# First stage of an eight-block model: VectorE makes every weighting and product that GpSimd shared in before

## The chip, the cores and the metric

The kernel runs on the 8 cores of one Trainium2 chip. Every core holds its own 256 rows of the activations (16 sequences times 16 tokens of the 128) and goes through the whole model for them, as one launch, without exchanging anything with the others. The metric is device microseconds of the slowest core. A core has TensorE (PE, with its weight loads PEld), VectorE (DVE), ScalarE (ACT), GpSimd (POOL) and SyncE (SP), which here only issues DMAs.

## The reference, cut to what matters

Eight blocks stand one behind the other, each added to the activations `x` with a gate of its own. The change touches the first, a recurrence over time per channel (`_wkv`), whose keys are the layer norm of `x` and whose values are the context:

```
def step(carry, kv_t):
    aa, bb, pp = carry
    kt, vt = kv_t
    ww = u + kt
    q = jnp.maximum(pp, ww)
    e1, e2 = jnp.exp(pp - q), jnp.exp(ww - q)
    y_t = (e1 * aa + e2 * vt) / (e1 * bb + e2)
    ...                       # aa, bb decay by exp(w) and take in exp(k) * v and exp(k)
x = x + tanh(g_xattn[0]) * wkv(time_decay, time_first, layernorm(x), ctx)
x = x + tanh(g_ffn[0]) * fp8_matmul(layernorm(x), input2)
...                           # retention, experts, channel attention, gated, causal attention, 1.58 bit
```

## The kernel before, in words

**Stage one (`wkv_phase`).** A core needs, for its 16 tokens of each sequence, the state that all earlier tokens left. It therefore loads the rows of all 16 sequences (`xs`, 128 tokens on the partitions, 16 x 256 columns) in four loads of 4 sequences, normalizes them, and has ScalarE take `e = exp(k)` for each sequence (L378). Each `e` is then weighted with `lag`, the decay that a token's share has suffered by the time the core's own tokens begin (`weigh`, L329, one instruction of 128x256 for each sequence), and multiplied with the values (`times_v`, L336, one instruction of 128x1024 for a group of 4 sequences). TensorE sums both over the tokens with a selecting matrix (`state_b` for the weights, `state_a` for the products, L551): `sums[0]` is the start of `bb`, `sums[1]` that of `aa`. ScalarE copies each from PSUM (L389, L402), TensorE transposes each (L558).

**The own tokens.** TensorE transposes the core's own normalized rows (`own_rows`, L544), ScalarE takes their exponentials `e1` and `e2` (L386, L387), and `num = e2 * v` and `e1v = e1 * v` are formed (L422, L423). VectorE scales the start of `bb` (L511), scans over the tokens of all sequences (L517 into `sb`), adds `e2` (L522), takes reciprocals (L525, L529) and scans the numerators (L517 into `sa`). The quotients are transposed (L596) and added to `x` (L185). A barrier of all engines ends the stage.

**Who does what.** Each engine has its own list in program order, and there is no planner: semaphores alone tie the lists. Four sets of names decide the split. `LAG_OF_POOL = (0, 1)` gives the weighting of groups 0 and 1 to GpSimd, `V_OF_POOL = (2,)` the product of group 2; `DVE_ORDER` is the order of VectorE's share: product 0, weighting 2, product 1, weighting 3, product 3. VectorE enters that list only when it has finished the statistics of all 16 sequences and of its own rows. GpSimd enters its list as soon as the first exponentials are there. TensorE takes weights 0, weights 1, the own rows, products 0, weights 2, products 1, weights 3, products 3, products 2, in this order; the transposition of `sums[0]` stands behind the first two sequences of products 3. Ahead of weights 0, behind the last transposition of the states and at the end of the stage stand `keep_busy` calls, matmuls of ones whose result nobody reads.

**Other work in the stage.** Behind its shares GpSimd makes `num` and `e1v`, issues the load of `ca_sel` (512 KB, a selecting matrix that the fifth block reads, L425), adds keys for that block (`keys`, L429, two halves of 128x1024; the first half waits for ScalarE's two key parts, which ScalarE makes behind the copy of `sums[0]`), and takes part in the numerators (L436, L439). VectorE puts the rounding of the second block's weights to fp8 (L499, L169 to L172, two multiplications of factors, L502 and L504) between its share and the scan. SyncE issues all other loads of the stage at its start, in the order: sequences of group 0 and 1, constants, groups 2 and 3, the own rows, the values in two halves, `late` (fp8 weights and own values), keys, and the weights of later blocks.

Of the kernel before, what the change touches and what calls it, by code (L numbers as in the profile page):

```python
# [17 lines left out]
CH = C // P  # L18
# [12 lines left out]
ALU = mybir.AluOpType  # L31
# [172 lines left out]
LOADS = 4  # L204
BL = B // LOADS
SEQ = TO + 1
# [5 lines left out]
def parts_of(pack, widths):  # L212

    ends = [sum(widths[:n + 1]) for n in range(len(widths))]
    return [pack[:, end - width:end] for end, width in zip(ends, widths)]
# [15 lines left out]
def wkv_phase(nc, ctx, a, g):  # L231
# [12 lines left out]
    w_in, vt = parts_of(late, LATE_WIDTHS)  # L244
# [4 lines left out]
    vt = vt.rearrange("p (h b t) -> p h b t", h=CH, b=B)  # L249
# [7 lines left out]
    e1 = ph.sb("e1", [P, CH, B, SEQ])  # L257
    e1v = ph.sb("e1v", [P, CH, B, SEQ])
    e2 = ph.sb("e2", [P, CH, B, TO])
    sa = ph.sb("sa", [P, CH, B, SEQ])  # L260
    sb = ph.sb("sb", [P, CH, B, SEQ])
    num = ph.sb("num", [P, CH, B, TO])
# [15 lines left out]
    late_loaded = ph.sem("late_loaded")  # L278
# [4 lines left out]
    lag_ready = ph.sem("lag_ready")  # L283
# [15 lines left out]
    e12_ready = ph.sem("e12_ready")  # L299
# [7 lines left out]
    terms_ready = ph.sem("terms_ready")  # L307
# [5 lines left out]
    first_y_ready = ph.sem("first_y_ready")  # L313
    kst_ready = ph.sem("kst_ready")

    LAG_OF_POOL, V_OF_POOL = (0, 1), (2,)

    def rows(n):
        return slice(n * BL, (n + 1) * BL)

    def count(groups, n, of_pool):

        return sum((m in groups) == of_pool for m in range(n + 1))

    def weigh(engine, eng, n, of_pool):

        for b in range(n * BL, (n + 1) * BL):
            eng.wait_ge(e_ready, b + 1)
            engine.tensor_tensor(e[:, b], e[:, b], lag[:], ALU.mult).then_inc(eb_by[of_pool], 1)  # L329

    def times_v(engine, eng, n, of_pool):

        by = n in LAG_OF_POOL
        eng.wait_ge(eb_by[by], BL * count(LAG_OF_POOL, n, by))
        eng.wait_ge(v_loaded[n // 2], 16)
        engine.tensor_tensor(xs[:, rows(n)], e[:, rows(n)], g.v[:, rows(n)], ALU.mult).then_inc(ev_by[of_pool], 1)  # L336

    DVE_ORDER = ((0, times_v), (2, weigh), (1, times_v), (3, weigh), (3, times_v))

    with nc.Block(no_gpsimd_drain=True) as block:  # L340
        @block.sync
        def _(sp):
            def load_rows(n):
                sp.dma_start(xs[:, rows(n)], a["x_all"][rows(n)].rearrange("b t c -> t b c")).then_inc(x_loaded[n], 16)

            load_rows(0)
            load_rows(1)
            sp.dma_start(pack[:], a["consts"]).then_inc(pack_loaded, 16)
            load_rows(2)
            load_rows(3)  # L350
            sp.dma_start(g.x[:], a["x_own"].rearrange("n p c -> p n c")).then_inc(own_loaded, 16)
            for n in range(2):
                half = slice(n * B // 2, (n + 1) * B // 2)
                sp.dma_start(g.v[:, half], a["ctx"][half].rearrange("b t c -> t b c")).then_inc(v_loaded[n], 16)
            sp.dma_start(late[:], a["late"]).then_inc(late_loaded, 16)
            sp.dma_start(kin[:], a["ca_k"].rearrange("n p g c -> p n g c")).then_inc(kv_loaded, 16)
            sp.dma_start(g.va[:], a["ca_v"]).then_inc(g.va_loaded, 16)
            sp.dma_start(g.ret_pack[:], a["ret_pack"]).then_inc(g.ret_loaded, 16)
            sp.dma_start(g.vt[:], a["ctx_t"].rearrange("h p w -> p h w")).then_inc(g.vt_loaded, 16)
            for n in range(RAW // 2):  # L360
                load_experts(sp, a, g, n)
# [49 lines left out]
        @block.gpsimd  # L411
        def _(pool):
            nc.gpsimd.memset(g.ones_bf[:], 1.0).then_inc(ones_ready, 1)
            nc.gpsimd.memset(decay[:], 1.0).then_inc(decay_ready, 1)
            pool.wait_ge(lag_ready, 1)
            for n in LAG_OF_POOL:
                weigh(nc.gpsimd, pool, n, True)
            for n in V_OF_POOL:
                times_v(nc.gpsimd, pool, n, True)
            pool.wait_ge(late_loaded, 16)  # L420
            pool.wait_ge(e12_ready, 1 + 2 * CH)
            nc.gpsimd.tensor_tensor(num[:], e2[:], vt, ALU.mult).then_inc(terms_ready, 1)  # L422
            nc.gpsimd.tensor_tensor(e1v[:, :, :, 1:SEQ], e1[:, :, :, 1:SEQ], vt, ALU.mult).then_inc(terms_ready, 1)  # L423

            nc.gpsimd.dma_start(g.ca_sel[:], a["ca_sel"]).then_inc(g.ca_sel_loaded, 16)  # L425

            def keys(b):
                pool.wait_ge(key_parts, 2 * (b + 1))
                nc.gpsimd.tensor_tensor(g.kst[:, b], kin[:, b], khi[:, b], ALU.add).then_inc(kst_ready, 1)  # L429

            keys(0)

            pool.wait_ge(first_added, 1)
            for h in range(CH):
                pool.wait_ge(scanned, h + 1)
                nc.gpsimd.tensor_tensor(num[:, h], num[:, h], sa[:, h, :, 0:TO], ALU.add).then_inc(num_ready, 1)  # L436
            pool.wait_ge(num_ready, 1)
            pool.wait_ge(inv_ready, 1)
            nc.gpsimd.tensor_tensor(num[:, 0], num[:, 0], e2[:, 0], ALU.mult).then_inc(first_y_ready, 1)  # L439
            keys(1)  # L440
            pool.wait_ge(kst_ready, NT)

        @block.vector
        def _(dve):
# [48 lines left out]
            dve.wait_ge(lag_ready, 1)  # L493
            for engine_group, work in DVE_ORDER:
                work(nc.vector, dve, engine_group, False)
            dve.wait_ge(late_loaded, 16)
            const.on(nc.vector.tensor_scalar(first_v[:], vt[:, :, :, 0], first, None, ALU.mult))

            const(nc.vector.tensor_scalar(w_in, w_in, scales[:, 1:2], None, ALU.mult))  # L499
            for rounding in e4m3_steps(nc, g.fp8_wq[:], w_in, w_power):  # L500
# [1650 lines left out]
def program(nc, a, out):  # L2151
    g = Shared()
    g.out = out
    with ExitStack() as outer:
# [21 lines left out]
        with ExitStack() as ahead:  # L2176
            ph = Phase(nc, ahead, "ahead")
            g.moe_raw = ph.sb("moe_raw", [P, RAW, 3 * C])
            g.moe_loaded = [ph.sem(f"moe_loaded{n}") for n in range(RAW // 2)]
            g.ret_pack = ph.sb("ret_pack", [P, sum(RET_WIDTHS)])  # L2180
            g.ret_loaded = ph.sem("ret_loaded")
            for phase in (wkv_phase, fp8_phase):
                with ExitStack() as inner:
                    phase(nc, inner, a, g)
            with ExitStack() as ctx:
                ph = Phase(nc, ctx, "experts")
                g.high = ph.sb("high", [P, RING, 3 * C], F32R)
                g.low = ph.sb("low", [P, RING, 3 * C], F32R)
                g.sel = ph.sb("sel", [CR, MOE_TILES * P], F32R)
                g.gate_w = ph.sb("gate_w", [P, CH, NE])  # L2190
                g.gate_w_loaded = ph.sem("gate_w_loaded")
                g.sel_loaded = ph.sem("sel_loaded")
                with ExitStack() as inner:
                    retention_phase(nc, inner, a, g)
                g.xh = ph.sb("xh", [P, CH, ROWS], F32R)
                g.xl = ph.sb("xl", [P, CH, ROWS], F32R)
                g.cbt = ph.sb("cbt", [CR, ROWS], F32R)
                with ExitStack() as inner:
                    gated_phase(nc, inner, a, g, "moe", MOE_TILES, 5, True)
# [168 lines left out]
```

## Time and profile before

| what | us |
| --- | --- |
| median of 3 runs, lowest, highest | 313.72, 311.89, 335.23 |
| the profiled execution | 312.7 |
| its span on core 7, the slowest of 308.8 to 310.7 | 310.7 |
| TensorE busy in that span | 250.0 (80%) |
| VectorE busy | 207.2 (67%) |
| ScalarE busy | 131.4 (42%) |
| GpSimd busy | 99.0 (32%) |
| stage one, up to VectorE's first instruction of stage two | 50.1 |

The span is the time from the first to the last instruction of a core. The profiled execution took 2.0 us more than the span of its slowest core. All positions in time below are us from the start of that span. Stage one is the first sixth of the run. An instruction that waits for a resource inside its engine is shown as a long instruction, not as idle time, so durations of like instructions have to be held beside each other.

### The profile page before, as it was taken

To read this page: it belongs to the slowest core of one execution; us is meant where nothing else is said; L and a number is where in the kernel's file an instruction comes from. 1 tells how busy PE (TensorE), PEld (TensorE's weight loads), DVE (VectorE), ACT (ScalarE), POOL (GpSimd) and SP (SyncE) were. 2 spreads that over 40 slices of the span, in tenths; PEclk is the share of its full clock that TensorE was granted. 3 is DMA by queue.
4 is the path that set the end of the run, shared out by engine and by line. 5 is a ranking of instruction groups with operands and counts; after the bars stand their busy time and mean duration, and the time that the engine had idled before them with its cause. 6 is when DMAs were issued, how large, how long until landed. Compare 5 with 4: busy or idle time off the path is not lost. (4 is left out here: it accounts for less than half of the span.)

```text
span 310.7 us, 6472 instructions; the slowest of 8 cores (308.8 to 310.7 us)
## 1 busy us (share of the span) xinstructions
PE 250.0 (80%) x2524; PEld 213.3 (69%) x2524; DVE 207.2 (67%) x572; ACT 131.4 (42%) x264; POOL 99.0 (32%) x93
## 2 busy tenths in 40 slices
PE   0278739659998999999999888887599869998774
PEld 0223338558997989999998876544498768987462
DVE  1799997850736626754555777872785749878793
ACT  1445420200601416555642335664276745991521
POOL 1157432320680003988870100000260093003350
PEclk9999998959999999999999999999999999999995
DMA  6999990270053000355000550000390160000000
GB/s 160 265 322 320 332 316 26 31 190 3 3 203 103 3 0 2 108 198 190 16 0 2 155 169 2 4 2 0 107 300 3 29 209 1 3 0 2 0 2 34
DMA packets 12365, 29.63 MB, mean 95 GB/s; under 512 B 1118, under 2 KB 6254, under 8 KB 11502
## 3 DMA queue, kind: packets, MB, share of 16 engines
q1 hardware_dynamic: 12096, 27.83, 28.2%
q0 software_dynamic: 240, 1.40, 2.1%
q8 instruction: 20, 0.33, 0.4%
q14 instruction: 9, 0.07, 0.1%
HBM read 28.96 MB, written 0.26 MB: 94 GB/s over the span
## 5 line engine op out<-in xcount | busy, mean ns | idle before, releaser
L1168 POOL TENSOR_TENSOR experts_low<-ahead_moe_raw,experts_high 128x768 fp32r<-128x768 f32 x18 | 35.1, 1961 | 34.9 <-ACT experts_high L1132 34.8
L1057 POOL TENSOR_TENSOR swi_x_low<-swi_w_swi_raw,swi_x_high 128x768 fp32r<-128x768 f32 x3 | 6.8, 2288 | 52.2 <-ACT swi_x_high L1051 52.2
L1405 DVE TENSOR_REDUCE ca_neg_max<-ca_ps_m 128x2 fp32r<-128x512 f32 x32 | 20.6, 684 | 4.4 <-PE ca_ps_m L1501 4.4
L1467 ACT ACTIVATE ca_prob<-ca_ps_s 128x512 f32<-128x512 f32 x32 | 16.5, 602 | 9.0 <-PE ca_ps_s L1522 8.3
L820 POOL TENSOR_TENSOR experts_low<-ahead_moe_raw,experts_high 128x768 fp32r<-128x768 f32 x8 | 14.8, 1883 | 16.9 <-ACT experts_high L802 16.9
L1206 DVE TENSOR_TENSOR moe_hid_l<-moe_hid,moe_hid_h 128x512 fp32r<-128x512 f32 x13 | 14.2, 1095 | 8.9 <-ACT moe_hid_h L1155 8.9
L194 PE MATMUL wkv_ps_free<-all_ones_bf 128*128 128x128 bf16 x100 | 7.7, 249 | 13.7 <-DVE wkv_shift L456 13.7
L194 PE MATMUL ret_ps_bank<-all_ones_bf 128*128 128x128 bf16 x204 | 18.4, 226 | 0.0
L1180 DVE TENSOR_TENSOR moe_silu<-moe_silu,moe_ps_u 128x512 f32<-128x512 f32 x13 | 8.9, 687 | 14.1 <-ACT moe_silu L1138 14.1
L194 PEld LDWEIGHTS wkv_ps_free<-all_ones_bf 128*128 128x128 bf16 x100 | 7.2, 113 | 13.8 <-issue 13.7
L1241 PE MATMUL moe_ps_g<-experts_xh,experts_high 128*128 128x256 f32 x52 | 15.1, 290 | 1.8 <-POOL experts_low L1168 1.1
L194 PEld LDWEIGHTS ret_ps_bank<-all_ones_bf 128*128 128x128 bf16 x204 | 15.7, 115 | 0.4
L1132 ACT CAST experts_high<-ahead_moe_raw 128x768 fp32r<-128x768 f32 x18 | 14.9, 829 | 1.1 <-PE moe_ps_y L1264 1.1
L1264 PE MATMUL moe_ps_y<-experts_high,moe_hid_h 128*128 128x256 f32 x52 | 14.8, 285 | 0.5 <-DVE moe_hid_l L1206 0.5
L1786 ACT ACTIVATE causal_prob<-causal_ps_s,causal_neg 128x128 f32<-128x128 f32 x32 | 11.3, 377 | 8.8 <-DVE causal_neg L1729 8.8
L1241 PE MATMUL moe_ps_u<-experts_xl,experts_high 128*128 128x256 f32 x52 | 14.7, 283 | 0.0
L1241 PE MATMUL moe_ps_u<-experts_xh,experts_high 128*128 128x256 f32 x52 | 14.7, 283 | 0.0
L1241 PE MATMUL moe_ps_g<-experts_xh,experts_low 128*128 128x256 f32 x52 | 14.7, 283 | 0.0
L1241 PE MATMUL moe_ps_u<-experts_xh,experts_low 128*128 128x256 f32 x52 | 14.7, 283 | 0.0
L1264 PE MATMUL moe_ps_y<-experts_low,moe_hid_h 128*128 128x256 f32 x52 | 14.7, 283 | 0.0
L1264 PE MATMUL moe_ps_y<-experts_high,moe_hid_l 128*128 128x256 f32 x52 | 14.7, 283 | 0.0
L1241 PE MATMUL moe_ps_g<-experts_xl,experts_high 128*128 128x256 f32 x52 | 14.7, 283 | 0.0
(389 smaller groups left out, 784.0 us busy)
## 6 DMA issues: line engine op xcount, KB each, us to landing
ahead_moe_raw<-in_moe_w SPq DMA_DIRECT2D x13, 768.0 KB, 5.6
swi_w_swi_raw<-in_swi_w SPq DMA_DIRECT2D x1, 2304.0 KB, 11.0
wkv_xs<-in_x_all SPq DMA_DIRECT2D x4, 512.0 KB, 8.5
all_v<-in_ctx SPq DMA_DIRECT2D x2, 1024.0 KB, 16.6
all_vt<-in_ctx_t SPq DMA_DIRECT2D x1, 2048.0 KB, 22.5
wkv_kin<-in_ca_k SPq DMA_DIRECT2D x1, 1024.0 KB, 12.5
ahead_ret_pack<-in_ret_pack SPq DMA_DIRECT2D x1, 1024.0 KB, 15.2
last_bit_raw<-in_bit_gate_w SPq DMA_DIRECT2D x1, 1024.0 KB, 7.7
```

The costliest lines, as they stand in the source:

```text
L194: nc.tensor.matmul(bank[:, 0:P], g.ones_bf[:], g.ones_bf[:], start=True, stop=True)
L820: nc.gpsimd.tensor_tensor(g.low[:, t % RING], g.moe_raw[:, t % RAW], g.high[:, t % RING], ALU.subtract).then_inc(w_low, 1)
L1057: nc.gpsimd.tensor_tensor(g.low[:, t], g.swi_raw[:, t], g.high[:, t], ALU.subtract).then_inc(self.even_low, 1)
L1132: nc.scalar.copy(g.high[:, t % ring], g.moe_raw[:, t % RAW]).then_inc(high_ready, 1)
L1168: nc.gpsimd.tensor_tensor(g.low[:, t % ring], g.moe_raw[:, t % RAW], g.high[:, t % ring], ALU.subtract).then_inc(low_ready, 1)
L1180: nc.vector.tensor_tensor(silu[:, p % 2], silu[:, p % 2], ps_u[p % 2][:], ALU.mult).then_inc(prod_ready, 1)
L1206: nc.vector.tensor_tensor(hid_l[:, p % 2], hid[:, p % 2], hid_h[:, p % 2], ALU.subtract).then_inc(hid_l_ready, 1)
L1241: ins = nc.tensor.matmul(dst[:, cols], wt[:, t % ring, at], xt[:, h], start=(m == 0), stop=(m == 3 * CH - 1))
L1264: ins = nc.tensor.matmul(ps_y[:, r], ht[:, p % 2, at], wt[:, t % ring, 2 * C:3 * C], start=(t == 0 and m == 0 and r == 0), stop=(t == tile ...
L1405: nc.vector.tensor_reduce(neg_max[:, u % 2, :, m, MAXROW:MAXROW + 1], ps_m[(NBLK * u + m) % 3][:], AX.X, ALU.max, negate=True).then_inc(ma ...
L1467: nc.scalar.activation(prob[:, u % 3, m], ps_s[e % 3][:], ACT.Exp).then_inc(s_taken, 1)
L1786: nc.scalar.activation(prob[:, n % 2, i], ps_s[n % 2][:, i], ACT.Exp, bias=neg[:, u:u + 1], accum_out=total[:, u:u + 1]).then_inc(prob_rea ...
```

## The change

GpSimd's two tuples become empty, VectorE takes each group's weighting and product one after the other (group 0, 1, 2, 3), and the two products with the own values move from GpSimd to VectorE, behind `first_v`, in exchanged order. The wait of VectorE for the own exponentials (`e12_ready`) now stands ahead of them. GpSimd keeps its two memsets, the issue of `ca_sel`'s load, both halves of the keys and its part in the numerators. TensorE's order is as before.

```
-    LAG_OF_POOL, V_OF_POOL = (0, 1), (2,)
+    LAG_OF_POOL, V_OF_POOL = (), ()
...
-    DVE_ORDER = ((0, times_v), (2, weigh), (1, times_v), (3, weigh), (3, times_v))
+    DVE_ORDER = tuple((n, work) for n in range(LOADS) for work in (weigh, times_v))
...
             nc.gpsimd.memset(decay[:], 1.0).then_inc(decay_ready, 1)
-            pool.wait_ge(lag_ready, 1)
-            for n in LAG_OF_POOL:
-                weigh(nc.gpsimd, pool, n, True)
-            for n in V_OF_POOL:
-                times_v(nc.gpsimd, pool, n, True)
-            pool.wait_ge(late_loaded, 16)
-            pool.wait_ge(e12_ready, 1 + 2 * CH)
-            nc.gpsimd.tensor_tensor(num[:], e2[:], vt, ALU.mult).then_inc(terms_ready, 1)
-            nc.gpsimd.tensor_tensor(e1v[:, :, :, 1:SEQ], e1[:, :, :, 1:SEQ], vt, ALU.mult).then_inc(terms_ready, 1)
 
             nc.gpsimd.dma_start(g.ca_sel[:], a["ca_sel"]).then_inc(g.ca_sel_loaded, 16)
...
             const.on(nc.vector.tensor_scalar(first_v[:], vt[:, :, :, 0], first, None, ALU.mult))
+            dve.wait_ge(e12_ready, 1 + 2 * CH)
+            nc.vector.tensor_tensor(e1v[:, :, :, 1:SEQ], e1[:, :, :, 1:SEQ], vt, ALU.mult).then_inc(terms_ready, 1)
+            nc.vector.tensor_tensor(num[:], e2[:], vt, ALU.mult).then_inc(terms_ready, 1)
 
             const(nc.vector.tensor_scalar(w_in, w_in, scales[:, 1:2], None, ALU.mult))
```

## Rows read from the trace of the kernel before

**Rows 1.** The page's head and the timeline where stage two begins.

```profile
span 310.7 us, 6472 instructions; the slowest of 8 cores (308.8 to 310.7 us)
...
50.11 0.25 DVE L111 BATCH_NORM_AGGREGATE fp_mean_var<-all_stats 128x2 f32<-128x6 f32 x2 [0.61 <-PEq L340]
```

**Rows 2.** Timeline, VectorE's share of the first stage: start, us, idle before it.

```profile
22.73 1.19 DVE L336 TENSOR_TENSOR wkv_xs<-wkv_e,all_v 128x1024 f32<-128x1024 f32 x1
...
23.84 1.43 DVE L329 TENSOR_TENSOR wkv_e<-wkv_e,wkv_lag 128x256 f32<-128x256 f32 x4
...
25.17 1.22 DVE L336 TENSOR_TENSOR wkv_xs<-wkv_e,all_v 128x1024 f32<-128x1024 f32 x1
25.34 3.26 POOL L336 TENSOR_TENSOR wkv_xs<-wkv_e,all_v 128x1024 f32<-128x1024 f32 x1 [5.43 <-DVE wkv_e L329]
...
26.31 5.64 DVE L329 TENSOR_TENSOR wkv_e<-wkv_e,wkv_lag 128x256 f32<-128x256 f32 x4
...
31.99 1.22 DVE L336 TENSOR_TENSOR wkv_xs<-wkv_e,all_v 128x1024 f32<-128x1024 f32 x1
```

**Rows 3.** Timeline from the first copy of sums to the second scan.

```profile
32.74 0.36 ACT L389 COPY wkv_sums<-wkv_ps_sum 16x256 f32<-16x256 f32 x1 [5.01 <-PE wkv_ps_sum L551]
...
35.43 2.33 POOL L429 TENSOR_TENSOR all_kst<-wkv_kin,wkv_khi 128x1024 fp32r<-128x1024 f32 x1 [3.36 <-ACT wkv_kin L397]
35.45 2.87 DVE L172 TENSOR_TENSOR all_fp_wq<-wkv_late,wkv_sa 128x512 bf16<-128x512 f32 x1
...
38.84 0.39 DVE L511 TENSOR_SCALAR wkv_e<-wkv_ps_state,wkv_ch 128x16 f32<-128x16 f32 x2
39.26 1.34 DVE L517 TENSOR_TENSOR_SCAN wkv_sb<-wkv_decay,wkv_e 128x272 f32<-128x272 f32 x2
...
40.64 0.69 DVE L522 TENSOR_TENSOR wkv_e<-wkv_e,wkv_sb 128x512 f32<-128x512 f32 x1
...
43.32 1.28 DVE L517 TENSOR_TENSOR_SCAN wkv_sa<-wkv_decay,wkv_e1v 128x272 f32<-128x272 f32 x2
```

**Rows 4.** Timeline, TensorE's state sums, then the groups of L551 from 13 to 19.

```profile
15.50 5.33 PE L551 MATMUL wkv_ps_sum<-wkv_e,wkv_pack 128*16 128x256 f32 x16
...
22.60 0.67 PE L544 MATMUL wkv_ps_k<-all_ident,wkv_num 128*128 128x128 f32 x4 [1.77 <-DVE wkv_num L489]
...
25.71 1.89 PE L551 MATMUL wkv_ps_sum<-wkv_e,wkv_pack 128*16 128x256 f32 x8
...
27.44 1.89 PE L551 MATMUL wkv_ps_sum<-wkv_xs,wkv_pack 128*16 128x256 f32 x8
...
L551 PE MATMUL wkv_ps_sum<-wkv_e,wkv_pack 128*16 128x256 f32 x9 | 3.8, 608 | 0.0
```

**Rows 5.** Stretches: length, busy us of each engine, PEclk, DMA share, GB/s.

```profile
41.90:46.40 4.50, 0.00 (x0) 0.00 (x0) 4.47 (x5) 0.00 (x0) 2.27 (x4) 0.99 0.92 311
46.40:49.65 3.25, 2.79 (x20) 2.50 (x20) 1.83 (x5) 0.00 (x0) 2.51 (x1) 0.50 0.16 62
...
62.70:65.40 2.70, 0.01 (x1) 0.01 (x1) 2.66 (x13) 0.00 (x0) 1.05 (x1) 0.62 0.84 206
65.40:70.07 4.67, 4.67 (x25) 4.22 (x26) 1.02 (x4) 0.59 (x1) 0.00 (x0) 0.50 0.73 198
```

**Rows 6.** Timeline, VectorE's statistics of the loads and what they wait for.

```profile
9.05 1.40 DVE L451 BATCH_NORM_STATS2 wkv_stats<-wkv_xs 128x6 f32<-128x256 f32 x4 [1.05 <-DMA wkv_xs<-in_x_all]
...
15.40 1.41 DVE L451 BATCH_NORM_STATS2 wkv_stats<-wkv_xs 128x6 f32<-128x256 f32 x4 [0.52 <-DMA wkv_xs<-in_x_all]
```

**Rows 7.** DMA: a queue's share of 31:42, the load's time to landing, two stretches.

```profile
q0 software_dynamic: 144, 0.52, 17.0%
...
all_ca_sel<-in_ca_sel POOLq DMA_DIRECT2D x1, 512.0 KB, 9.7
...
3.00:11.00 8.00, 0.00 (x0) 0.00 (x0) 3.32 (x16) 0.91 (x6) 0.00 (x0) 1.00 1.02 284
11.00:15.00 4.00, 1.30 (x13) 1.33 (x14) 3.63 (x23) 1.80 (x4) 0.66 (x1) 1.00 0.80 194
```

## The prediction

> **What bounds the kernel now.** I read the page first, for the span, 310.7 us, and what lies around it: the profiled execution took 312.7 us, so 2.0 more; the median of the three runs shown is 313.72, 1.0 above this execution. The change touches the first sixth of the span, so the busy shares of the whole say nothing of it; and the page's chain of waits covers only the last stage. I therefore read the timeline from 0 to 50 us. Stage two starts on VectorE at 50.11, behind a barrier of all engines [rows 1], and what stage one loses or gains goes through to the end.
>
> Backwards from there: the quotients need the second scan (43.32), this the reciprocal, this L522, this the first scan (39.26), this L511 at 38.84 [rows 3]. VectorE has no idle time between 22.73 and that point, though ScalarE could copy the sums of all weights at 32.74. So VectorE's list bounds stage one. But part of it is no work. Four weightings of 128x256 begun at 23.84 take 1.33 us up to the next instruction, 0.33 each; the same four begun at 26.31 take 5.68, up to 31.99, and beside them lie GpSimd's three products with two SBUF inputs, from 25.34 on [rows 2]. L172 takes 2.87 us beside the 2.33 of GpSimd's keys, where a VectorE product of the same 128x512 takes 0.69 [rows 3]. Each time the VectorE instruction ends some 0.56 us after GpSimd's ends (35.43 + 2.33 = 37.76; 35.45 + 2.87 = 38.32). The two engines take turns, one whole instruction at a time.
>
> **VectorE's list, item by item.** Before: 22.73 to 38.84, 16.11 us.
> - The stretched weighting of group 3 loses 5.68 - 1.33 = 4.35.
> - L172 loses 2.87 - 0.69 = 2.18, provided that GpSimd's keys come later; they do (below).
> - Eight weightings come in: 8 x 0.333 = 2.66. The product of group 2 comes in: the step from 25.17 to 26.31, 1.14 [rows 2].
> - `e1v` and `num` come in, 128x512 with two inputs: 2 x 0.69 = 1.38, as L522 [rows 3].
> - The new wait for the own exponentials holds back the fp8 steps and L511 behind it. It costs nothing if they are there by 32.8 (below).
>
> Sum 16.11 - 4.35 - 2.18 + 2.66 + 1.14 + 1.38 = 14.76, so L511 could begin at 37.5, 1.3 earlier. The seven GpSimd items removed (11.6 us of its time) gain nothing beyond the two stretches.
>
> **TensorE's list** is what becomes late. Before, weights 0 and 1 were summed from 15.50 to 20.83 [rows 4], behind GpSimd's weightings. Now the first weighting ends at 23.15, and TensorE is idle from 15.56 to 23.2. All eight groups have to follow. A group is 1.73 us (25.71 to 27.44), the own rows 0.5 [rows 4]. After an idle stretch of this length the clock is down: it fell to 0.50 at 46.4 after idling since 41.87 and was back only at 49.65; another time half clock lasted from 65.4 to 70.07 under full load [rows 5]. So at the lower of the two levels, 1.2 GHz, TensorE works for 2.8 to 4.7 us; the first sums of before, with 608 ns for a matmul that otherwise takes 379, show that the time may be 5.2 us (13.7 to 18.9), although PEclk reads 1.00 there [rows 4]. I take 4. There a group costs 3.4 (eight at 0.43). Then weights 0 end at 26.6, weights 1 at 28.6, own rows 29.1, products 0, weights 2, products 1, weights 3 with 1.73 each at 36.0; with the drain X = 36.2 for the sum of all weights (before 32.7). With 2.8 us X is 35.5, with 5.2 it is 36.8. VectorE's weightings of group 3 end at 31.6, so TensorE is the later one. The own exponentials follow the own rows by some 1.7 us: 30.9, ahead of 32.8. The state needs two sequences of products 3 (0.9) and its transposition (0.3) more, X + 1.2 = 37.4: level with VectorE's 37.5.
>
> **GpSimd's keys** follow the copy by 2.69 (32.74 to 35.43) [rows 3]: now X + 2.72 = 38.9. VectorE scans from 37.9 to 39.3, two inputs each. GpSimd gets its turn at 39.3, holds 2.33, to 41.6, and L522 ends 0.56 behind it, at 42.2; before it ended at 41.33. So the stall leaves L172 and falls on L522, and stage one ends **0.9 later**. The bounds: with X 36.8, 1.3 later; without a collision 1.3 earlier. I take the collision, since L172's row is exactly this pair. The second state has no part in it: it is ready at X + 5.0, 41.2, and the second scan needs it at 44.2.
>
> **The load of `ca_sel`** moves most of all. It stood behind all of GpSimd's shares and was issued at 31.29; nothing holds it now, and it is issued at 1.4, behind the memsets. It costs the 16 DMA engines 17.0% of 11 us = 1.87 us [rows 7]. Between 3 and 11 us these are full (share 1.02), and VectorE waits there for rows: 1.05 us ahead of 9.05, 0.52 ahead of 15.40 [rows 6]. From 11 to 15 the share is 0.80, which could absorb 0.8 [rows 7]. The second load's delay passes whole, since between 9.05 and 13.48 all steps hang on it; the fourth load's passes less what was absorbed. Bounds: 0 if the rows go first, 1.87 if all of it goes ahead. I take **1.4**: of 1.87, the part that falls ahead of the second load and is not absorbed, the mean of 1.07 and 1.87 rounded down. The loads behind (values, `late`, keys) shift too, but have 3 us and more. No other queue is passed: SyncE's list is unchanged.
>
> One more step: TensorE would idle 3 us, not 4.9, ahead of the last transpositions; were the clock still up, they would cost 0.67 instead of 1.09, a gain of 0.4 [rows 4]. I take nothing, as the clock once fell after 2.3 us (idle from 61.1, and a mean of 0.62 from 62.7 to 65.4 puts the fall at 63.35) [rows 5].
>
> **Sum.** 312.7 + 0.9 + 1.4 = **315.0**, 1.3 above the median shown.
>
> **Rivals.** *A, the load is hidden.* GpSimd's queue took 9.7 us for 512 KB beside the other queue, a thin share [rows 7]; so rows may go mostly first and the gap at 11 to 15 takes the rest. Against it: the engines are full up to 11. Time 312.7 + 0.9 = 313.6.
>
> *B, no collision, load hidden (faster).* If X is later or earlier than L522 by 2 us, the keys meet a one-input instruction (the reciprocal, 1.75 us). VectorE's 1.3 is kept: 311.4. Against it: X ties both to each other.
>
> *C, slower.* The loads of rows are made of small pieces and the one of `ca_sel` of large ones. If the two queues alternate, rows get half of the engines during the 9.7 us to landing and lose 4.85 us: 312.7 + 0.9 + 4.85 = 318.4. It decides if the second load lands after 13 instead of 9.05. The engine time of 1.87 speaks against it.
>
> *D, all of it ahead of the rows.* Nine of the 144 pieces fall to each engine; taken in one turn, the load puts the full 1.87 ahead of the second load of rows: 312.7 + 0.9 + 1.87 = 315.5. For it: only the first rows are under way at 2.3. Against it: 9.7 us to landing in the trace, where one turn would be short. The Trainium skill ("DMA: Bandwidth & Descriptors", the part on arbitration) says that an engine goes round its queues a whole packet at a time, typically 9 to 17 descriptors; this load would be one packet for each engine, so by that rule the sum would be D's.
>
> On the position of that load the Trainium skill ("SBUF — State Buffer", the box on GpSimd-issued DMAs) has a rule too: descriptors of a GpSimd load cannot be written while VectorE runs in a two-port mode. No row here shows it; by it the load would start without delay at 1.4, where VectorE is idle, which speaks against A.
>
> **How the numbers follow.** Forecast 0.45, A 0.2, B 0.12, C 0.08, D 0.1, something in later stages 0.05. The range 311.4 to 317.2 reaches from B over the forecast to its upper bounds together (312.7 + 1.3 + 1.87 = 315.9) and 1.3 for the distance between this execution and a median; C lies outside. A change of 2% is 6.3 us, about what a measurement of this kernel can tell from no change; no case reaches it, only C with a later stage's stall could (0.04), and a gain of that size would need nearly half of VectorE's list (0.02). So within 2%: 0.94.
>
> **What would show it.** The statistics of groups 1 and 3 should begin about 1.4 later (10.4 and 16.8); the issue of `ca_sel` at 1.4. VectorE's sixteen weightings should take 0.33 each. TensorE's first eight L551 should show some 600 ns. The keys should begin beside the scans, and L522 or a scan should last over 2 us, L172 0.69. Wrong if the second load lands at 9.05 as before, if L522 takes 0.69, or if VectorE idles ahead of L511 by more than 0.5 us (then TensorE is the bound).

## The result, and the profile after

The changed kernel takes 314.68 us (median of 15 executions) against 313.06 for the kernel before: ratio 1.0058, 95% interval 1.0041 to 1.0075. The forecast was 315.0, 1.0041 times the median known then. Measured against 2% that is no change, but its interval excludes 1, so it is a loss, of 1.8 us (0.58%). Of the executions, those in which a die's cores show a lower clock and the time is over 1.5% longer (one of the 15 here, 332.17 us) are left out of every ratio and mean below.

The page's head and its groups of engines, the rows that answer to [rows 1] and to the table:

```profile
span 314.2 us, 6471 instructions; the slowest of 8 cores (308.6 to 314.2 us)
PE 251.6 (80%) x2524; PEld 215.3 (69%) x2524; DVE 206.9 (66%) x583; ACT 131.8 (42%) x264; POOL 87.2 (28%) x82
```

GpSimd lost 11.8 us of work, and VectorE, which took all of it over, is busy for 206.9 instead of 207.2 us (core 5 here, core 7 before): what it took over is no longer than the waits, counted as busy, that went. The second thing to see is the spread, 308.6 to 314.2 where it was 308.8 to 310.7. So two numbers are kept for each kernel below: **M**, the span averaged over the eight cores and all executions compared, and **E**, how far the slowest core lies above that average in a mean execution. Before: M 309.6, E 1.0. After: M 310.7 (0.2 either way), E 2.0 (0.3). About half of the loss is work of every core, half is that the slowest core stands out more. M and E of the kernel before come from its executions beside the experiments; beside the changed kernel it was some 0.2 us slower in the mean (312.9 for 312.7), which goes with the two parts adding up to 2.1 and not to 1.8. Differences of M to the changed kernel below some 0.3 us are therefore not told apart.

The timeline of the changed kernel's slowest core (5), its early load and the statistics that wait for rows, against [rows 6]:

```profile
1.37 0.79 POOL L416 DMA_DIRECT2D all_ca_sel<-in_ca_sel  x1
...
9.13 1.41 DVE L442 BATCH_NORM_STATS2 wkv_stats<-wkv_xs 128x6 f32<-128x256 f32 x4 [0.97 <-DMA wkv_xs<-in_x_all]
...
14.08 1.41 DVE L442 BATCH_NORM_STATS2 wkv_stats<-wkv_xs 128x6 f32<-128x256 f32 x4 [0.45 <-DMA wkv_xs<-in_x_all]
...
17.32 1.40 DVE L442 BATCH_NORM_STATS2 wkv_stats<-wkv_xs 128x6 f32<-128x256 f32 x4 [1.83 <-DMA wkv_xs<-in_x_all]
```

The second load is where it was (9.05 before); the third and the fourth are late, the fourth by 1.9 us (15.40 before). The same core, from the first sums to the second scan, against [rows 3, 4]:

```profile
23.97 6.31 PE L545 MATMUL wkv_ps_sum<-wkv_e,wkv_pack 128*16 128x256 f32 x16 [8.32 <-DVE wkv_e L329]
...
37.42 0.69 DVE L172 TENSOR_TENSOR all_fp_wq<-wkv_late,wkv_sa 128x512 bf16<-128x512 f32 x1
...
39.06 0.39 DVE L505 TENSOR_SCALAR wkv_e<-wkv_ps_state,wkv_ch 128x16 f32<-128x16 f32 x2 [0.43 <-PE wkv_ps_state L552]
39.48 1.34 DVE L511 TENSOR_TENSOR_SCAN wkv_sb<-wkv_decay,wkv_e 128x272 f32<-128x272 f32 x2
40.60 2.36 POOL L420 TENSOR_TENSOR all_kst<-wkv_kin,wkv_khi 128x1024 fp32r<-128x1024 f32 x1 [38.45 <-ACT wkv_kin L397]
40.85 2.66 DVE L516 TENSOR_TENSOR wkv_e<-wkv_e,wkv_sb 128x512 f32<-128x512 f32 x1
...
45.50 1.27 DVE L511 TENSOR_TENSOR_SCAN wkv_sa<-wkv_decay,wkv_e1v 128x272 f32<-128x272 f32 x2
```

L172 is down to 0.69, and L516 (L522 before) is up from 0.69 to 2.66: the stall has moved, and the two scans are 6.02 us apart instead of 4.06. On seven cores it is this pair; on core 4 the keys start inside the scans, which take 3.49 for 1.34.

The next table has the mean of the eight cores in one profiled execution, in us, for each stretch on VectorE (worked out from the timelines). The two shifts are the instructions that write `wkv_shift` (L456 before, L447 after): the first ends the statistics of groups 0 and 1, the second those of groups 2 and 3, and ScalarE's exponentials start behind each.

| stretch | before | after | after, range |
| --- | --- | --- | --- |
| start to the first shift | 12.85 | 13.21 | |
| first to second shift | 8.55 | 7.89 | 6.81 to 9.58 |
| second shift to the state's scaling (L511 before, L505 after) | 16.80 | 16.01 | 15.88 to 16.31 |
| first scan to second scan | 4.06 | 6.05 | 6.02 to 6.21 |
| second scan to stage two | 6.77 | 6.55 | 6.33 to 6.80 |
| stage two | 9.28 | 9.64 | 8.94 to 11.00 |
| stage three to the end | 250.75 | 251.34 | |

Stage one as a whole is 0.7 us longer (50.13 for 49.45, with 0.42 between scaling and first scan in both); the other 0.95 us by which this execution's mean is longer lie in stage two (0.36) and behind it (0.59).

Two things stood in no term of the prediction's sum. First, on cores whose rows come in time the two shifts are 6.81 us apart instead of 8.43: the timeline of before, while GpSimd weights groups 0 and 1,

```profile
18.44 0.90 DVE L484 TENSOR_SCALAR wkv_decay<-wkv_decay,wkv_ch 128x272 f32<-128x272 f32 x1
19.25 0.69 DVE L148 TENSOR_SCALAR wkv_rstd<-wkv_root 128x10 int32<-128x10 int32 x1
19.86 0.35 DVE L485 TENSOR_SCALAR wkv_decay<-wkv_decay,wkv_ch 128x272 f32<-128x272 f32 x1
```

shows L484 at 0.90 where its twin L485, after GpSimd's last weighting, takes 0.35, and L148 at 0.69 where the same line takes 0.17 in the changed kernel. On four other cores L485 is at 0.90 too, and the three excesses (0.55, 0.55 and 0.52) are the 1.62 us. Second, stage two takes 11.0 us on two cores (0 and 5), here stretches of the changed kernel's cores 5 and 3 (length, busy us of PE, PEld, DVE, ACT, POOL, PEclk, DMA share, GB/s):

```profile
49.80:56.80 7.00, 6.16 (x62) 5.93 (x60) 6.35 (x35) 0.00 (x0) 1.29 (x1) 0.51 0.01 3
```

```profile
49.80:56.80 7.00, 6.24 (x102) 5.65 (x99) 5.65 (x25) 0.71 (x2) 0.00 (x0) 1.00 0.01 2
```

Core 5's clock is at 0.51 of full, its matmuls of ones fill 51.84 to 59.3, and the transpositions of `q` come at 59.29, 2.5 us after the last step of VectorE's rounding began (56.77; 0.5 to 1.3 us before).

### The profile page after: what moved, and what is told of

It is laid out like the page before. It is cut to its first block and busy times, and to the rows that moved or that the text cites. A ratio compares the mean times of both kernels' runs of the same rounds, so it can differ in the third digit from the quotient of the medians.

```text
span 314.2 us, 6471 instructions; the slowest of 8 cores (308.6 to 314.2 us)
## 1 busy us (share of the span) xinstructions
PE 251.6 (80%) x2524; PEld 215.3 (69%) x2524; DVE 206.9 (66%) x583; ACT 131.8 (42%) x264; POOL 87.2 (28%) x82
## 5 line engine op out<-in xcount | busy, mean ns | idle before, releaser
L1200 DVE TENSOR_TENSOR moe_hid_l<-moe_hid,moe_hid_h 128x512 fp32r<-128x512 f32 x13 | 13.8, 1064 | 8.9 <-ACT moe_hid_h L1149 8.9
L814 POOL TENSOR_TENSOR experts_low<-ahead_moe_raw,experts_high 128x768 fp32r<-128x768 f32 x8 | 14.8, 1883 | 16.8 <-ACT experts_high L796 16.8
L194 PE MATMUL wkv_ps_free<-all_ones_bf 128*128 128x128 bf16 x100 | 7.3, 241 | 13.8 <-DVE wkv_shift L447 13.8
L545 PE MATMUL wkv_ps_sum<-wkv_e,wkv_pack 128*16 128x256 f32 x32 | 10.1, 480 | 8.3 <-DVE wkv_e L329 8.3
L194 PEld LDWEIGHTS wkv_ps_free<-all_ones_bf 128*128 128x128 bf16 x100 | 6.8, 108 | 13.8 <-issue 13.8
L420 POOL TENSOR_TENSOR all_kst<-wkv_kin,wkv_khi 128x1024 fp32r<-128x1024 f32 x2 | 4.9, 2458 | 38.4 <-ACT wkv_kin L397 38.4
## 6 DMA issues: line engine op xcount, KB each, us to landing
wkv_kin<-in_ca_k SPq DMA_DIRECT2D x1, 1024.0 KB, 13.8
```

The costliest lines, as they stand in the source:

```text
L194: nc.tensor.matmul(bank[:, 0:P], g.ones_bf[:], g.ones_bf[:], start=True, stop=True)
L545: ins = nc.tensor.matmul(ps_sum[part], before[:, b], src[:, b], start=(b == order[0] * BL), stop=(b == (order[-1] + 1) * BL - 1))
L814: nc.gpsimd.tensor_tensor(g.low[:, t % RING], g.moe_raw[:, t % RAW], g.high[:, t % RING], ALU.subtract).then_inc(w_low, 1)
L1200: nc.vector.tensor_tensor(hid_l[:, p % 2], hid[:, p % 2], hid_h[:, p % 2], ALU.subtract).then_inc(hid_l_ready, 1)
```

## The experiments

M and E in us. Kernels of one group (e1 to e4, e5 to e8, e9 to e12) ran on one chip beside the kernel before, which gave M 309.6 to 309.7 and E 1.0 to 1.1 in each group. There are 11 or 12 executions of each, of e10 to e12 only 6.

| kernel | ratio to before | 95% interval | M | E |
| --- | --- | --- | --- | --- |
| the change | 1.0058 | 1.0041 to 1.0075 | 310.7 | 2.0 |
| e1, `ca_sel` late | 1.0022 | 1.0007 to 1.0038 | 309.6 | 1.8 |
| e2, keys behind L516 | 1.0046 | 1.0030 to 1.0063 | 310.5 | 1.6 |
| e3, before with `ca_sel` early | 1.0016 | 1.0002 to 1.0030 | 310.2 | 1.1 |
| e4, TensorE kept busy | 1.0043 | 1.0025 to 1.0061 | 310.3 | 1.7 |
| e5, gap filled | 1.0052 | 1.0022 to 1.0083 | 310.1 | 2.2 |
| e6, 52 matmuls in stage two | 1.0030 | 1.0005 to 1.0054 | 309.9 | 1.7 |
| e7, own products alone | 0.9977 | 0.9958 to 0.9996 | 308.9 | 1.1 |
| e8, without own products | 1.0052 | 1.0033 to 1.0071 | 311.1 | 1.2 |
| e9, keys behind L518 | 0.9983 | 0.9969 to 0.9998 | 308.6 | 1.5 |
| e10, e7 and keys as in e9 | 0.9934 | 0.9917 to 0.9951 | 307.5 | 1.0 |
| e11, e10 and 52 matmuls | 0.9913 | 0.9896 to 0.9930 | 306.8 | 1.0 |
| e12, the change with all three repairs | 0.9928 | 0.9911 to 0.9945 | 307.2 | 1.1 |

**The early load (e1, e3).**

```
+            pool.wait_ge(e12_ready, 1 + 2 * CH)
             nc.gpsimd.dma_start(g.ca_sel[:], a["ca_sel"]).then_inc(g.ca_sel_loaded, 16)
```

> The changed kernel, but the load of ca_sel waits for the own exponentials, so that it is issued at about 31 us instead of 1.4. Theory 1 (the early load of ca_sel holds up the rows of groups 2 and 3): on all eight cores the statistics of group 3 begin behind those of group 2 or wait less than 0.8 us, the second shift comes 6.8 to 7.4 us after the first (6.8 to 9.6 over the cores of the changed kernel), and the time falls by 0.8 to 2 us, to about 0.998 of the kernel before. Theory 2 (the rows' landing times scatter by themselves, the load is hidden): the second shift still comes up to 9 us after the first on some cores, and the time stays at 1.006 of the kernel before.

M falls by 1.1 to that of before, and the shifts are 6.8 to 7.8 us apart instead of 6.8 to 9.6. Theory 1 holds in its mechanism (on two cores the shifts are 7.7 and 7.8 apart and not at most 7.4); the ratio is 1.0022 and not the 0.998 that it named, so the load was not all. Of the 1.1 us, 0.3 lie ahead of the first shift (13.21 to 12.87), where four cores of the changed kernel wait up to 0.5 us for the constants, and 0.75 between the shifts (7.89 to 7.14).

e3 is the kernel before with the issue moved up behind the memsets.

```
             nc.gpsimd.memset(decay[:], 1.0).then_inc(decay_ready, 1)
+            nc.gpsimd.dma_start(g.ca_sel[:], a["ca_sel"]).then_inc(g.ca_sel_loaded, 16)
             pool.wait_ge(lag_ready, 1)
...
-            nc.gpsimd.dma_start(g.ca_sel[:], a["ca_sel"]).then_inc(g.ca_sel_loaded, 16)
```

> The kernel before, with one line moved: GpSimd issues the load of ca_sel right behind its two memsets. Theory 1 (the early load costs the first stage up to 1.9 us on the cores where group 3 lands last): the statistics of group 3 wait on several cores for their load, up to 17.4 us, the distance of the two shifts grows from 8.4 to 8.7 us to as much as 10 on some cores, and the time rises by 0.5 to 1.9 us, 1.002 to 1.006. Theory 2 (the load is hidden): 1.000 with the shifts 8.4 to 8.7 apart.

M rises by 0.6, the time by 0.16% (just clear of zero). Core 3 of it, timeline:

```profile
9.19 1.41 DVE L451 BATCH_NORM_STATS2 wkv_stats<-wkv_xs 128x6 f32<-128x256 f32 x4 [1.31 <-DMA wkv_xs<-in_x_all]
14.23 1.40 DVE L451 BATCH_NORM_STATS2 wkv_stats<-wkv_xs 128x6 f32<-128x256 f32 x4
16.81 1.41 DVE L451 BATCH_NORM_STATS2 wkv_stats<-wkv_xs 128x6 f32<-128x256 f32 x4 [1.18 <-DMA wkv_xs<-in_x_all]
```

The fourth load is late here too, but the distance of the shifts stays at 8.4 to 8.9, not the 10 expected: GpSimd's weightings held that stretch up anyway, so part of the lateness was hidden. The mean distance grows by 0.1 only (8.64 for 8.55), and what is lost lies ahead of the first shift (13.34 for 12.85), at the constants. That explains why the same early load costs 0.6 on the kernel before and 1.1 on the changed one, in which this cover is gone.

**The collision (e2, e9).** In e2 the first half of the keys waits for L516.

```
+            pool.wait_ge(steps, 2 * CH + 1)
             keys(0)
```

> The changed kernel, but GpSimd's first half of the keys (L420) waits until VectorE has added sb to e2 (L516). Theory 1 (the two engines take turns for whole instructions with two SBUF inputs, and L516 waits for the keys): L516 takes 0.69 us instead of 2.66 on every core, the distance from the scan into sb to the scan into sa falls from 6.03 to 4.1 to 4.5 us, since the keys now lie beside the reciprocal, and the time falls by 1.5 to 2 us, to 0.999 to 1.001 of the kernel before. Theory 2 (the stall only moves on): the scan into sa or GpSimd's additions wait for the keys, the distance stays above 5.5 us, and the time at 1.005.

L516's counterpart L517 is at 0.69 on all cores, but the time hardly moves (M -0.2, and no difference that the intervals show). The two scans begin 6.3 us apart on five cores and 4.05 on three. Timelines of cores 0 and 2:

```profile
39.93 2.46 DVE L519 TENSOR_SCALAR wkv_e<-wkv_e,wkv_pack 128x32 f32<-128x32 f32 x1
...
39.98 2.35 POOL L420 TENSOR_TENSOR all_kst<-wkv_kin,wkv_khi 128x1024 fp32r<-128x1024 f32 x1 [37.83 <-DVE wkv_e L517]
```

```profile
38.90 0.26 DVE L519 TENSOR_SCALAR wkv_e<-wkv_e,wkv_pack 128x32 f32<-128x32 f32 x1
39.19 1.75 DVE L520 RECIPROCAL wkv_e<-wkv_e 128x256 f32<-128x256 f32 x1
40.85 1.71 DVE L512 TENSOR_TENSOR_SCAN wkv_sa<-wkv_decay,wkv_e1v 128x272 f32<-128x272 f32 x2
```

An instruction of 32 columns with one tensor input waits for the whole of GpSimd's keys, or slips in ahead of them, while the reciprocal beside them takes its usual 1.75. The stall only moved on, as theory 2 had it, but to an instruction that neither theory named: two inputs are not the condition. e9 waits for this instruction too.

```
+            pool.wait_ge(steps, 2 * CH + 2)
             keys(0)
```

> The changed kernel, but GpSimd's first half of the keys waits until VectorE has finished L516 and the small L518 behind it, so that only the reciprocal (1.75 us, one input) lies beside it. Theory 1 (the collision costs VectorE's list 2.0 us, and L518, with one input, can be held up as well, as it was on five cores when the keys waited for L516 alone): the scans into sb and sa are 4.0 to 4.1 us apart on all cores, the first scan into sa takes 0.4 us longer, the mean span over the cores falls by about 1.5 us from 310.7, and the time is 0.999 to 1.002 of the kernel before. Theory 2 (the keys then hold up the reciprocal too): the scans stay 6 us apart and the time at 1.005.

Timeline of core 4 of e9:

```profile
39.36 0.69 DVE L517 TENSOR_TENSOR wkv_e<-wkv_e,wkv_sb 128x512 f32<-128x512 f32 x1
40.09 0.26 DVE L519 TENSOR_SCALAR wkv_e<-wkv_e,wkv_pack 128x32 f32<-128x32 f32 x1
40.38 1.75 DVE L520 RECIPROCAL wkv_e<-wkv_e 128x256 f32<-128x256 f32 x1
40.43 2.35 POOL L420 TENSOR_TENSOR all_kst<-wkv_kin,wkv_khi 128x1024 fp32r<-128x1024 f32 x1 [38.27 <-DVE wkv_e L519]
42.05 1.93 DVE L512 TENSOR_TENSOR_SCAN wkv_sa<-wkv_decay,wkv_e1v 128x272 f32<-128x272 f32 x2
...
46.23 0.63 PE L591 MATMUL wkv_ps_y<-all_ident,wkv_num 128*128 128x128 f32 x4 [1.42 <-DVE wkv_num L527]
...
49.03 5.30 PE L194 MATMUL fp_ps_free<-all_ones_bf 128*128 128x128 bf16 x92 [1.29 <-PEq L340]
```

All scans are 4.06 us apart, the second one pays 0.66, and M falls by 2.1, the time from 1.0058 to 0.9983, a little more than theory 1 had (1.5, and 0.999 at the least). Not all of it is the collision itself. From the second scan to stage two the cores take 0.56 longer (7.11 for 6.55), and stage two is back to 8.95 on all eight cores, 0.69 less in the mean: TensorE, with the scans closer together, is idle for 1.4 to 2.3 us ahead of the last transpositions instead of 2.7 to 3.5, and its 92 matmuls of ones take 5.3 us. So the wait gives some 1.4 net in stage one and 0.7 by the clock. Even so the collision is the largest single cost in the changed kernel.

**TensorE's list (e4).**

```
-            keep_busy(nc, g, ps_free[:], 8)
+            keep_busy(nc, g, ps_free[:], 58)
             state_b(0)
```

> The changed kernel, but TensorE does 116 matmuls of ones instead of 16 ahead of the first weights, so that it works through the gap (15.6 to 24 us) in which it was idle. Theory 1 (TensorE's clock is down at 24 us and makes the sum of all weights 1.5 to 2 us later, but VectorE's list hides nearly all of it): the first 16 L545 take some 3.8 instead of 6.3 us, VectorE does not wait ahead of L505, L505 comes at most 0.5 us earlier, the keys come earlier and hold up a scan or L516 as before, and the time changes by less than 0.5 us against the changed kernel (1.004 to 1.006 of the kernel before). Theory 2 (TensorE's list is the bound of the stage): L505 and everything behind it come 1.5 us or more earlier, and the time falls to 1.001.

The first sixteen L545 take 3.77 us on core 1 (5.81 there in the changed kernel, 6.31 on its core 5), so TensorE indeed ran at half speed at first in the changed kernel. M gains 0.4. The keys come earlier and now begin ahead of the scans on six cores, inside them on two (core 1, timeline):

```profile
37.65 2.34 POOL L420 TENSOR_TENSOR all_kst<-wkv_kin,wkv_khi 128x1024 fp32r<-128x1024 f32 x1 [35.51 <-ACT wkv_kin L397]
37.92 3.27 DVE L511 TENSOR_TENSOR_SCAN wkv_sb<-wkv_decay,wkv_e 128x272 f32<-128x272 f32 x2
```

The collision follows the keys: the first scans now take 3.3 to 3.5 us on all eight cores. In the profiled executions the scaling comes only 0.13 us earlier in the mean (15.88 for 16.01, no core waits for TensorE any more), so nearly all of TensorE's lateness of some 2.5 us was hidden behind VectorE's list; most of what the mean stretches gain is in stage two (9.22 for 9.64). The ratio is 1.0043, not told apart from the changed kernel's.

**The clock in stage two (e5, e6).** e5 lengthens the filler ahead of the last transpositions of stage one, e6 shortens the one ahead of those of `q` (`keep_busy` makes two matmuls for each count).

```
-            keep_busy(nc, g, ps_free[:], 34)            # e5
+            keep_busy(nc, g, ps_free[:], 56)
...
-                keep_busy(nc, g, ps_free[:], 2 if r else 46)            # e6
+                keep_busy(nc, g, ps_free[:], 2 if r else 26)
```

> The changed kernel with 112 matmuls of ones instead of 68 behind the last transposition of the states, so that TensorE is not idle for 2.7 us ahead of the last transpositions of the stage. Theory 1 (this idle time lets the clock fall, on some cores so late that half clock lasts into stage two, whose 92 matmuls of ones then take 7.5 us instead of 5.2 and hold up the transpositions of q): the clock is 1.00 from 50 to 58 us on all eight cores, the last transpositions take 0.63 us on all of them, the transpositions of q follow the rounding by 0.5 to 1.2 us everywhere, and the time falls by 1 to 2 us, to 1.000 to 1.003 of the kernel before. Theory 2 (the fall does not come from this gap): some core still shows 0.50 in stage two, and the time is 1.005.

> The changed kernel with 52 instead of 92 matmuls of ones ahead of the first transpositions of stage two. Theory 1 (where the clock is at half in stage two, this fixed number of matmuls is the critical path): even at 0.11 us each they take 5.6 us, against 4.9 to 5.4 for VectorE's rounding, so no core loses more than 0.3 us there; the stage takes 8.9 to 9.2 us on all cores instead of up to 11.0, and the time falls by 1 to 2 us, to 1.000 to 1.003. Theory 2 (the cores that pay it are not the slowest in most executions): 1.004 to 1.006.

In e5 the clock is 1.00 through stage two on all eight cores, the last transpositions take 0.63 and stage two takes 8.95 (8.94 to 8.95), as theory 1 has it: the idle time, 2.7 us on those cores and 0.3 to 1.4 in e5, was the cause. M falls by 0.6. But E stays (2.2), and the time, 1.0052, is not told apart from the changed kernel's by its wide interval; the expected gain of 1 to 2 us did not come. In e6 the clock still falls:

```profile
49.60:54.60 5.00, 5.00 (x48) 5.00 (x49) 4.96 (x31) 0.00 (x0) 0.00 (x0) 0.50 0.01 3
```

(a stretch of core 0) and stage two takes 8.95 on all cores all the same, since 52 matmuls at half clock take 5.48 us. M falls by 0.8, the ratio to 1.0030, whose interval still overlaps the changed kernel's. What the recorded clocks of all executions add: in the changed kernel 27 of 112 cores have a mean clock of 0.965, with a mean span of 312.2 against 310.3 for the others, and in 12 of 14 executions the slowest core is one of them. The two of them that the kept trace shows, cores 0 and 5, are those with 11.0 us in stage two. In e6 16 of 96 cores have this clock, their span is 310.2 against 309.9, and only in 3 of 12 is the slowest one of them. So on about a quarter of the cores the fixed number of matmuls cost the changed kernel nearly 2 us (read from the clock, not from traces, but for these two), and the metric takes the slowest of eight.

**The parts alone (e7, e8).** e7 is the kernel before with the two own products moved to VectorE; e8 is the changed kernel with these two back on GpSimd.

```
             pool.wait_ge(e12_ready, 1 + 2 * CH)            # e7, from before; e8 is the reverse, from the change
-            nc.gpsimd.tensor_tensor(num[:], e2[:], vt, ALU.mult).then_inc(terms_ready, 1)
-            nc.gpsimd.tensor_tensor(e1v[:, :, :, 1:SEQ], e1[:, :, :, 1:SEQ], vt, ALU.mult).then_inc(terms_ready, 1)
...
             const.on(nc.vector.tensor_scalar(first_v[:], vt[:, :, :, 0], first, None, ALU.mult))
+            dve.wait_ge(e12_ready, 1 + 2 * CH)
+            nc.vector.tensor_tensor(e1v[:, :, :, 1:SEQ], e1[:, :, :, 1:SEQ], vt, ALU.mult).then_inc(terms_ready, 1)
+            nc.vector.tensor_tensor(num[:], e2[:], vt, ALU.mult).then_inc(terms_ready, 1)
```

> One part of the change alone, on the kernel before: only the two products with the own values go to VectorE; GpSimd keeps the weightings of groups 0 and 1, the product of group 2, and issues the load of ca_sel behind them (about 28.6 us). Theory 1 (GpSimd's products cost VectorE more in stretched weightings than they save): the weightings of group 3 take some 3.5 us instead of 5.6, VectorE's list gains 2.2 and pays 1.3, the keys still hold up one instruction, and the time is 0.996 to 0.999 of the kernel before. Theory 2 (the keys come earlier and fall on more of the fp8 steps): 1.000 to 1.003.

Timeline of core 7 of e7:

```profile
26.28 1.42 DVE L329 TENSOR_TENSOR wkv_e<-wkv_e,wkv_lag 128x256 f32<-128x256 f32 x4
27.11 2.80 POOL L336 TENSOR_TENSOR wkv_xs<-wkv_e,all_v 128x1024 f32<-128x1024 f32 x1 [7.09 <-DVE wkv_e L329]
27.74 3.25 DVE L336 TENSOR_TENSOR wkv_xs<-wkv_e,all_v 128x1024 f32<-128x1024 f32 x1
```

M falls by 0.7 (0.9977, theory 1's range). On this core and three others GpSimd's product waits for VectorE's weightings and then holds up one VectorE product, 3.25 for 1.2; on the other four it comes first and the weightings take 3.6 instead of 5.6, as theory 1 had it. Either way one instruction of VectorE waits where three did.

> The other part alone: the changed kernel, but GpSimd makes the two products with the own values again, behind the wait for the own exponentials, and issues the load of ca_sel behind them (about 35 us). Theory 1 (products on GpSimd hold up two-input instructions of VectorE one for one): VectorE saves 1.3 us of products and loses 1.5 to 2.5 in the product of group 3 and the fp8 steps, the scan into sb begins at most 0.5 us earlier or later counted from the second shift than in the changed kernel, the early load is gone (second shift 6.8 to 7.4 us after the first), and the time is as with the late load alone, 1.001 to 1.004. Theory 2 (they fit between): the scan into sb comes 1.2 us earlier and the time is 0.997 to 0.999.

M is 311.1, 1.5 above before: the weightings and the product of group 2 alone lose, and the own products give 1.5 of it back (e8 to e1, which differ in them and by a few us in the issue of `ca_sel`). The scaling of the state comes 16.70 us after the second shift, 0.7 later than in the changed kernel, so theory 2 is out; of theory 1, the half us at most and the time of the changed kernel with a late load (1.001 to 1.004) were missed as well, 1.0052. In the profiled executions the list accounts for 0.7 of the 1.5; another 0.4 each lies in stage two and behind it (9.91 for 9.54, 251.69 for 251.30), and why is not shown.

**Towards a faster kernel (e10, e11, e12).** e10 is e7 with the keys' wait of e9, e11 adds e6's number, e12 is the changed kernel with e1's wait and both of these.

```
+            pool.wait_ge(steps, 2 * CH + 2)            # e10, e11, e12
             keys(0)
...
-                keep_busy(nc, g, ps_free[:], 2 if r else 46)            # e11, e12
+                keep_busy(nc, g, ps_free[:], 2 if r else 26)
...
+            pool.wait_ge(e12_ready, 1 + 2 * CH)            # e12
             nc.gpsimd.dma_start(g.ca_sel[:], a["ca_sel"]).then_inc(g.ca_sel_loaded, 16)
```

> The kernel before, with the two products with the own values on VectorE, and GpSimd's first half of the keys behind L518's counterpart. Theory 1 (two waits for GpSimd are taken off VectorE's list, those of the weightings of group 3 and of the fp8 rounding): L172 takes 0.69 us, the scan into sb begins 14.2 us after the second shift instead of 16.4, provided TensorE's state is ready (its list has 1 to 1.5 us to spare), the mean span falls by 1.5 to 2.2 us from 308.9, and the time is 0.991 to 0.994 of the kernel before. Theory 2 (TensorE's list then bounds the stage): VectorE waits for the state and the gain is under 1 us, 0.995 to 0.997.

> As the run before it, and with 52 instead of 92 matmuls of ones ahead of the first transpositions of stage two. Theory 1 (the clock in stage two costs single cores time when the last transpositions of stage one find it still up): 0.5 to 1 us less than without it, 0.989 to 0.992 of the kernel before. Theory 2 (with the clock down in the gap on all cores, as in the kernel before, this part gains nothing): equal to the run before it within 0.3 us.

> The changed kernel with all three repairs: load of ca_sel behind the own exponentials, first half of the keys behind L518, 52 matmuls of ones in stage two. Theory 1 (the three costs add: 1.1 us of early load, 1.5 of collision, 0.8 of clock): mean span 307.2 to 308, time 0.990 to 0.994 of the kernel before. Theory 2 (one of them hides another, above all TensorE's list, which is 0.4 us behind VectorE's on some cores): 0.996 to 0.999.

In e10 the scaling comes 13.8 us after the second shift, on every core, for 16.8 before, and VectorE does not wait for TensorE: 0.9934, theory 1. e11 reaches 0.9913, 2.7 us below the kernel before, with stage two at 8.95 instead of 9.71; M is 0.7 lower than e10's where theory 2 allowed 0.3. e12 comes to 0.9928. The three costs taken out of the changed kernel are worth 3.5 us of M; one by one they gave 1.1, 2.1 and 0.8, which would be 4.0, but the last two overlap, as e9 alone brought stage two back to 8.95. e11 and e12 differ in who makes the weightings and the product of group 2 (and by some us in the issue of `ca_sel`). e11 is the faster by 0.4 of M, though the intervals of the two times overlap; in the traces e12 gains 1.6 between the shifts (6.97 for 8.54) and loses 2.15 behind them (15.99 for 13.84). So even repaired, moving them shows no gain.

## Why the prediction came out as it did

The time and the direction held; several steps behind them did not, and their misses partly cancel. The forecast put all of its 2.3 us (0.9 and 1.4) into stage one, which is only 0.7 longer in the mean of the cores; the rest of the measured loss is the clock in stage two, something behind it and the wider spread E, for which the sum had no term. That 314.68 came so close to 315.0 is in good part luck.

- **VectorE's list.** Forecast 1.3 us shorter from the second shift to the scaling, measured 0.79 (0.84 to 0.99 where VectorE does not wait). The two stretches went as said. The term that was too small is the group's length: 2.60 us from weighting to weighting (26.10 to 28.70), not 2.47; four groups make 0.5. Two readings were off without harm: what left GpSimd are eleven instructions (93 to 82), not seven, and on four of the eight cores of the kernel before the keys held up not L172 but L502 behind it, an instruction of one column (2.18 us).
- **A stretch left out.** That GpSimd's weightings held up VectorE's own second normalization by up to 1.6 us was missed: they were priced as harmless work ("gain nothing beyond the two stretches"), from 14.34 on. The changed kernel gains 1.6 where the rows come in time; where the fourth load is late, its statistics still reach the second shift in 5.4 us for 6.5.
- **The load of `ca_sel`.** Forecast 1.4, measured 1.1 of M (e1). The step that failed is where: it was put on the second load, whose statistics begin at 8.7 us in the mean of the cores (8.5 before) and 9.13 on core 5; by the prediction's own sign ("wrong if the second load lands at 9.05 as before") this step was wrong. Core 5's timeline has both loads of groups 0 and 1 issued from 0.73 on, ahead of or beside the one of `ca_sel` at 1.37. The cost falls on what was issued behind it: the constants, the third and above all the fourth load (17.32 on core 5), unevenly over the cores. Rival D, all of it ahead of the rows, falls with it: the load took 9.7 us to land on core 5, and the second rows were on time. The Trainium skill's rule on arbitration ("DMA: Bandwidth & Descriptors", the part on arbitration), as it was applied there with one turn for the whole load, is not what these rows show.
- **TensorE's list.** X was put at 36.2 (35.5 to 36.8, where by its own terms the lower bound is 35.7); counted from the second shift it comes to 36.1 to 37.1 over the cores, core 5's being the latest. There TensorE ran at half speed for some 5.5 us, not 4 (an estimate: the sixteen matmuls took 6.31 us, 2.7 more than the 3.6 of e4, and at half speed half of the time is lost), though the profile's clock reads 1.00 in that stretch. So TensorE was the last by 0.3 to 0.4 on three of the cores (0, 3 and 5), and in e4 this wait is gone.
- **The collision.** Forecast: L522 ends 2.2 later than it could, stage one 0.9 later net. The scans are 2.0 farther apart, on all eight cores, and in e9, where the keys wait, they are back at 4.06. This step held. What it rested on, two-input instructions taking turns, was too narrow: L484, L148 and e2's L519 have one tensor input and wait as well. The Trainium skill ("SBUF — State Buffer", the section on the two sides of SBUF) has the pair of ports that VectorE and GpSimd share locked for a whole instruction, by VectorE also in its two-port modes. e2's rows would fit this for L519 (2.46 for 0.26), though no row shows the mode, and the reciprocal is not held (1.75 beside the keys).
- **The gap ahead of the last transpositions.** The gain of 0.4 was left out because the clock might fall. It stayed up on some cores, which gained 0.45, and fell a little later, into stage two, where the fixed 92 matmuls of ones then cost 2 us. The prediction asked what the fall would cost at the transpositions and not what runs behind them. That this is a part of the wider spread E follows from the clocks of the slowest cores; e5, which keeps the clock up there, did not lower E.
- **Not settled.** Stage three to the end is 0.6 us longer in the profiled execution of the changed kernel (251.34 for 250.75), 251.3 in e1, but 250.6 to 250.8 in e5 and e6. In the changed kernel the excess lies on cores 2 and 7 (252.6, where the kernel before has 249.7 to 251.6), and these are not the cores that pay in stage two. That the clock's phase carries over is a guess. Nor is it shown why E stays at 2.2 in e5, where the clock in stage two is up. No experiment changed the weightings alone without moving the product of group 2.

## What to carry to other kernels

Work taken off an engine that shares a resource leaves other waits behind it: price every instruction of both engines that lies side by side, before and after the move, by comparing twins (same form, different duration), and place the remaining instruction of the helper beside something that it does not hold up (e9: one wait, 2.1 us, of which 0.7 by way of the clock). What stood behind the removed work, here a load, starts earlier and needs a new place (1.1 us). Filler of a fixed number of instructions has to fit at the lower clock too, above all where the slowest of eight cores counts.

## What the runs showed of the hardware that was not expected

A VectorE instruction with one tensor input and 32 columns took 2.46 us instead of 0.26 beside a GpSimd addition of 2.35 us; a reciprocal beside the same addition did not change (1.75). A load of 512 KB from GpSimd's queue took 8.7 to 10.1 us to land when issued at 1.4 us, over the eight cores, and 9.7 to 10.6 when issued at 30 to 31; issued early, it delayed not the two loads of rows that SyncE had issued ahead of it or beside it but the constants and the rows issued behind it, of which the fourth load was 1.9 us late at 17.32, long after this load had landed. On core 5 of the changed kernel TensorE's half clock lasted from 49.9 to 56.7 us, with matmuls of ones all but without a break from 51.84 on.
